# The product of the values first in a step, its copy on the scalar engine, and new places for the norms and the choice of experts

## The diff under test

In every step the value product stands first on PE instead of after the sums, and ACT copies it out of PSUM where DVE did. The transposed inverse sums stand before the outputs. On POOL the second norm moves from the end of a step to the start of the next; the first norm's scaling moves from POOL to DVE, which does its statistics behind the maxima. DVE makes the choice of experts and the placing behind the second norm's statistics. At the start the key and value weights are split first, and the query weights in two halves. In the diff below, the hunks left out hold only the renumbered counts of the weight semaphore.

```diff
@@ -49,8 +49,9 @@
 TURNS = [((-1, stage, k), 0, bank) for stage, k, bank in
          (("x0", 0, 5), ("x0", 1, 4), ("k0", 0, 6), ("k0", 1, 7), ("q0", 0, 5), ("q0", 1, 4), ("x0", 2, 6), ("x0", 3, 7))]
 for _j in range(TB):
+    TURNS += [((_j, "value", 0), 0, 4)]
     TURNS += [((_j, "probsT", k), 1, (7, 5, 4, 6)[k]) for k in range(4)]
-    TURNS += [((_j, "outT", 0), 1, 7), ((_j, "sumT", 0), 1, 5), ((_j, "value", 0), 0, 4),
+    TURNS += [((_j, "sumT", 0), 1, 5), ((_j, "outT", 0), 1, 7),
               ((_j, "normT", 0), 3, 6), ((_j, "proj", 0), 2, 4), ((_j, "router", 0), 3, 6)]
     if _j == 2:
         TURNS += [((_j, "rank", 0), 2 * TB, 4)]
@@ -347,6 +348,13 @@
             WEIGHTS.append((w, wj_raw[:, n * KC * C:(n + 1) * KC * C],
                             hi[:, :, :].rearrange("p k n -> p (k n)"), lo[:, :, :].rearrange("p k n -> p (k n)")))
+        wq_raw = wj_raw[:, 0:KC * C].rearrange("p (k n) -> p k n", k=KC)
+        SPLITS = [(0, *WEIGHTS[0][1:])]
+        for i in range(2):
+            half = slice(i * C // 2, (i + 1) * C // 2)
+            SPLITS.append((1, wq_raw[:, :, half], wq_hi[:, :, half], wq_lo[:, :, half]))
+        SPLITS.append((2, *WEIGHTS[2][1:]))
+
         def wait_filled(eng, g, j, stage, part=0):
             eng.wait_ge(filled[turns.bank(stage, part)], nth(g, j, stage, part))
@@ -592,10 +600,10 @@
                 pe.wait_ge(S["ctx_split"], 1)
                 for i in range(2):
                     keys(take(0, -1, "k0", i), HALVES[i], 0, HT)
-                pe.wait_ge(S["w_split"], 2)
                 for j in range(2):
                     wait_emptied(pe, 0, -1, "x0", j)
                 for i in range(2):
+                    pe.wait_ge(S["w_split"], 2 + i)
                     queries(take(0, -1, "q0", i), HALVES[i], 0, HT)
                 for j in range(2, 4):
                     pe.wait_ge(S["xn1_ready"], j + 1)
@@ -621,6 +629,10 @@
                 tok = slice(j * SEQ, (j + 1) * SEQ)
                 if there(g, j, 0):
+                    b = take(g, j, "value")
+                    product(bank(b, SEQ), [((ctx_hi[:, tok], ctx_lo[:, tok]), (wkv_hi[:, C:2 * C], wkv_lo[:, C:2 * C]))]).then_inc(filled[b], 1)
+                if there(g, j, 0):
+
                     for i in range(2):
                         if not (is_first(g) and j == 0):
                             pe.wait_ge(S["exp_done"], 2 * (t - 1) + i + 1)
@@ -649,6 +661,14 @@
                         mm.then_inc(filled[b], 1)
                 if there(g, j, 1):
+                    pe.wait_ge(S["rinv_spread"], t)
+                    b = take(g, j, "sumT")
+                    for m in range(KC):
+                        mm = pe.transpose(psum[:, b, m * SEQ:(m + 1) * SEQ], rinv_wide[:, 4 * m:4 * m + 4, :].rearrange("s h d -> s (h d)"),
+                                          ident[0:SEQ, 0:SEQ])
+                    mm.then_inc(filled[b], 1)
+                if there(g, j, 1):
+
                     wait_emptied(pe, g, j - 1, "value")
                     b = take(g, j, "outT")
                     for m in range(KC):
@@ -658,18 +678,6 @@
                             mm = pe.matmul(psum[r * HD:(r + 1) * HD, b, m * SEQ:(m + 1) * SEQ], v_sb[:, (j + 1) % 2, h * HD:(h + 1) * HD],
                                            probsT[:, h, :], start=True, stop=True)
                     mm.then_inc(filled[b], 1)
-                if there(g, j, 1):
-
-                    pe.wait_ge(S["rinv_spread"], t)
-                    b = take(g, j, "sumT")
-                    for m in range(KC):
-                        mm = pe.transpose(psum[:, b, m * SEQ:(m + 1) * SEQ], rinv_wide[:, 4 * m:4 * m + 4, :].rearrange("s h d -> s (h d)"),
-                                          ident[0:SEQ, 0:SEQ])
-                    mm.then_inc(filled[b], 1)
-                if there(g, j, 0):
-
-                    b = take(g, j, "value")
-                    product(bank(b, SEQ), [((ctx_hi[:, tok], ctx_lo[:, tok]), (wkv_hi[:, C:2 * C], wkv_lo[:, C:2 * C]))]).then_inc(filled[b], 1)
                 def normT():
                     if there(g, j, 3):
@@ -848,17 +857,18 @@
                                ACT.Copy).then_inc(emptied[b], 1)
             def first_front():
+                weights_hi(0)
                 for j in range(2):
                     x_hi(0, -1, "x0", j, turns.bank("x0", j))
-                weights_hi(0)
+                weights_hi(1)
+                weights_hi(2)
                 for i in range(2):
                     evacuate(0, -1, "k0", i, kT, HALVES[i], 0, HT)
-                weights_hi(1)
                 for i in range(2):
                     evacuate(0, -1, "q0", i, qT, HALVES[i], 0, HT)
                 for j in range(2, 4):
                     x_hi(0, -1, "x0", j, turns.bank("x0", j))
-                weights_hi(2)
+                weights_hi(3)
             def body(g):
                 if is_first(g):
@@ -872,6 +882,10 @@
                         wait_filled(act, g, j, "sumT")
                         act.activation(rinvT[:, :], bank(b, P, GT), ACT.Copy).then_inc(emptied[b], 1)
+                    if there(g, j, 0):
+                        b = turns.bank("value")
+                        wait_filled(act, g, j, "value")
+                        act.activation(v_sb[:, j % 2, :], bank(b, SEQ), ACT.Copy).then_inc(emptied[b], 1)
                     if there(g, j, 1):
                         for i in range(4):
@@ -1027,13 +1041,6 @@
                 pool.wait_ge(S[made_sem], 2 * n - 1)
                 pool.tensor_tensor(rs[:, slot, 1:2], rs[:, slot, 0:1], neg_half[:, :], ALU.pow).then_inc(S[made_sem], 1)
-            def norm1(j, n):
-                inverse_root(mv1, rs1, j % 2, "stats1", "rstd1_made", n)
-                pool.wait_ge(S["rstd1_made"], 2 * n)
-                settled(pool)
-                pool.tensor_scalar(xn1[:, j, :], x_in[:, j, :], mv1[:, j % 2, 0:1], rs1[:, j % 2, 1:2],
-                                   ALU.subtract, ALU.mult).then_inc(S["xn1_ready"], 1)
-
             def split_context(n, g, half):
                 at, to = half * HT, (half + 1) * HT
@@ -1063,10 +1070,10 @@
                 pool.wait_ge(S["ids_moved"], n)
             for j in range(2):
-                norm1(j, j + 1)
+                inverse_root(mv1, rs1, j % 2, "stats1", "rstd1_made", j + 1)
             split_context(1, 0, 0)
             for j in range(2, 4):
-                norm1(j, j + 1)
+                inverse_root(mv1, rs1, j % 2, "stats1", "rstd1_made", j + 1)
             def body(g):
                 for j in range(TB):
@@ -1077,16 +1084,21 @@
                         pool.wait_ge(S["rinv_made"], t)
                         settled(pool)
                         pool.tensor_copy(rinv_wide[:, :, :], rinv[:, :].unsqueeze(2).to_broadcast([SEQ, HEADS, HD])).then_inc(S["rinv_spread"], 1)
+                    if there(g, j, 3):
+                        inverse_root(mv2, rs2, (j + 1) % 2, "stats2", "rstd2_made", t - 2)
+                        if there(g, j, 5):
+                            wait_filled(pool, g, j - 2, "normT")
+                            pool.wait_ge(xn2_stored[(j + 1) % 2], 16 * (2 * g + (j - 3) // 2))
+                        pool.wait_ge(S["rstd2_made"], 2 * (t - 2))
+                        settled(pool)
+                        pool.tensor_scalar(xn2[:, (j + 1) % 2, :], x1[:, (j + 1) % 2, :], mv2[:, (j + 1) % 2, 0:1], rs2[:, (j + 1) % 2, 1:2],
+                                           ALU.subtract, ALU.mult).then_inc(S["xn2_ready"], 1)
                     if j == 0 and before(g, NG):
                         split_context(2 * g + 2, g, 1)
                     if j == 2 and before(g, NG - 1):
                         split_context(2 * g + 3, g + 1, 0)
                     if before(g, NG - 1):
-                        if is_first(g):
-                            wait_filled(pool, 0, -1, "x0", j)
-                        else:
-                            wait_filled(pool, g - 1, j, "xT")
-                        norm1(j, t + TB + 1)
+                        inverse_root(mv1, rs1, j % 2, "stats1", "rstd1_made", t + TB + 1)
                     if routes(g - 1) and before(g, NG + 1):
                         if j == 0:
                             if isinstance(g, int) and g == 3:
@@ -1095,15 +1107,6 @@
                                 move_ids(g - 3)
                         if j < 3:
                             scatter(g - 2, ITEMS[3 * j:3 * j + 3])
-                    if there(g, j, 2):
-                        inverse_root(mv2, rs2, j % 2, "stats2", "rstd2_made", t - 1)
-                        if there(g, j, 4):
-                            wait_filled(pool, g, j - 1, "normT")
-                            pool.wait_ge(xn2_stored[j % 2], 16 * (2 * g + j // 2 - 1))
-                        pool.wait_ge(S["rstd2_made"], 2 * (t - 1))
-                        settled(pool)
-                        pool.tensor_scalar(xn2[:, j % 2, :], x1[:, j % 2, :], mv2[:, j % 2, 0:1], rs2[:, j % 2, 1:2],
```

(55 more changed lines are left out.)

## What the kernel has to compute

```python
x = x + xattn(layernorm(x), ctx)      # 16 heads of 32; q = x Wq', k,v = ctx Wkv'; causal softmax; Wout
x = x + ffn(layernorm(x))
# ffn: router = xf @ gate_w.T; probs = softmax(router); top 2 of 8 experts
#      expert: silu(x fc1') * (x fc2') @ proj'   (352 wide), weighted by its probability
#      shared: silu(x s1') * (x s2') @ proj_s'   (1408 wide), times sigmoid(x g')
```

## The kernel as it stood

| what | before |
|---|---|
| median of the timed runs | 1706.62 us |
| the profiled execution: own time / span | 1700.25 us / 1698.3 us |
| PE busy over the span | 1586.1 us (93%) |
| DVE, ACT, POOL busy over the span | 51%, 35%, 36% |
| 100 to 200 us: PE, DVE, ACT, POOL busy | 95.1, 62.3, 67.3, 46.6 us of 100 |
| 300 to 400 us: PE, DVE, ACT, POOL busy | 95.0, 65.0, 64.8, 60.6 us of 100 |
| 0 to 42.5 us: PE, DVE, ACT, POOL busy | 20.1, 17.0, 12.9, 21.8 us of 42.5 |

### One profiled run, no edit

One profiled execution on the slowest core, in us unless ns is written; L12 is line 12 of the kernel. 1 busy time (PEld: TensorE's weight loads), 2 busy tenths in 40 slices (PEclk: granted clock), 3 DMA queues, 4 the chain that ended last, 5 costly groups with the idle time before them and its releaser, 6 DMA issues.

```text
span 1698.3 us, 31215 instructions
## 1 busy us (share of the span) xinstructions
PE 1586.1 (93%) x11004; PEld 1345.1 (79%) x11004; DVE 864.2 (51%) x1660; ACT 595.1 (35%) x1913; POOL 615.7 (36%) x536
## 2 busy tenths in 40 slices
PE   4899999999981799999999999999999999999998
PEld 4787787787761699999999997888888888888886
DVE  3556666666645566676766665442222323232332
ACT  3766666666641233333333333321111111111111
POOL 5344556556445565555555560201010000000010
PEclk9999999999985899999999999999999999999999
DMA  4222233322221666666666664412030203021110
GB/s 150 75 83 80 84 88 89 88 81 70 65 63 28 220 233 244 232 248 242 255 238 240 238 238 168 143 68 88 13 101 24 99 25 99 25 93 31 50 50 25
DMA packets 82462, 202.67 MB, mean 119 GB/s; under 512 B 37424, under 2 KB 38448, under 8 KB 77648
## 3 DMA queue, kind: packets, MB, share of 16 engines
q1 hardware_dynamic: 70208, 168.44, 29.1%
q0 software_dynamic: 12176, 33.20, 6.0%
HBM read 153.64 MB, written 47.97 MB: 119 GB/s over the span
## 4 chain that ended last, share of the span: by engine, by line
PE 62%; DVE 3%; issue 2%; ACT 1%; DMA 0%; DVEq 0%; POOL 0%; ACTq 0%
PE psum L558 40%; PE psum L819 13%; PE psum L769 8%; PE psum L742 1%; DVE wj_lo L1443 1%; DVE h_c L1433 1%; ACT hc_hi L939 0%; DVE hc_lo L1438 0%; DVE gT_lo L1424 0%; DMA xg<-normed_dram,job_ids 0%; DVE nT_lo L1453 0%; DVE base L1519 0%; DVE ws_lo L1448 0%; ACT ws_hi L943 0%; POOL lists_dram L1053 0%
## 5 line engine op out<-in xcount | busy, mean ns | idle before, releaser
L1165 POOL DMA_INDIRECT routed<-expert_out_dram,slot_b x56 | 55.9, 997 | 575.3 <-DVE slot_b L1505 384.3
L558 PE MATMUL psum<-nT_hi,ws_hi 128*128 128x512 f32 x616 | 243.5, 395 | 3.5 <-DVE nT_lo L1453 3.5
L558 PE MATMUL psum<-nT_hi,ws_lo 128*128 128x512 f32 x616 | 245.0, 398 | 0.0
L558 PE MATMUL psum<-nT_lo,ws_hi 128*128 128x512 f32 x616 | 244.4, 397 | 0.0
L1492 DVE TENSOR_TENSOR h_s<-psum,silu_s 128x512 f32<-128x512 f32 x77 | 53.3, 692 | 364.5 <-PE psum L558 364.5
L558 PE MATMUL psum<-gT_hi,wj_hi 128*128 128x256 f32 (+1 forms) x840 | 233.9, 278 | 1.2 <-DVE gT_lo L1424 1.2
L558 PE MATMUL psum<-gT_hi,wj_lo 128*128 128x256 f32 (+1 forms) x840 | 233.6, 278 | 0.0
L558 PE MATMUL psum<-gT_lo,wj_hi 128*128 128x256 f32 (+1 forms) x840 | 233.5, 278 | 0.0
L1127 POOL TENSOR_SCALAR wj_hi<-wj_raw 128x2816 fp32r<-128x2816 f32 x68 | 137.0, 2031 | 145.8 <-PE psum L769 98.0
L891 ACT ACTIVATE probs<-psum,minus_max 112x112 f32<-112x112 f32 x512 | 176.8, 433 | 4.5 <-DVE minus_max L1242 4.5
L1443 DVE TENSOR_TENSOR wj_lo<-wj_raw,wj_hi 128x2816 fp32r<-128x2816 f32 x70 | 170.3, 2434 | 2.7 <-ACT wj_hi L975 2.7
(11 more groups left out here) (193 smaller groups left out, 3395.2 us busy)
## 6 DMA issues: line engine op xcount, KB each, us to landing
wj_raw<-in_w_experts SPq DMA_DIRECT2D x35, 2176.0 KB, 8.7
expert_out_dram<-y_c SPq DMA_DIRECT2D x35, 512.0 KB, 2.7
wj_raw<-in_w_shared SPq DMA_DIRECT2D x11, 768.0 KB, 4.4
x_in<-in_x SPq DMA_DIRECT2D x32, 224.0 KB, 3.8
x_res<-in_x SPq DMA_DIRECT2D x32, 224.0 KB, 3.0
x_dram<-x SPq DMA_DIRECT2D x32, 224.0 KB, 2.3
normed_dram<-xn SPq DMA_DIRECT2D x32, 224.0 KB, 3.2
normedT_dram<-xn2T SPq DMA_DIRECT2D x32, 224.0 KB, 3.8
```

The costliest lines, as they stand in the source:

```text
L558: mm = pe.matmul(out_ap, u, v, start=(n == 0), stop=(n == last))
L1165: pool.indirect_dma_start(out=routed[:, b % 2, c, :], out_offset=None, in_=expert_out_dram, in_offset=bass.IndirectOffsetOnAxis(ap=slot_b[ ...
```

## Measured

Run time went down by 2.5%.

| what | before | after |
|---|---|---|
| median of the timed runs | 1705.55 us | 1664.23 us (1659.77 to 1666.27) |
| ratio of the times, 95% interval | | 0.9753 [0.9728, 0.9778] |
| the profiled execution: own time / span | 1700.25 / 1698.3 us | 1659.77 / 1658.0 us |
| PE busy over the span | 93% | 95% |
| 300 to 400 us: PE, weight loads, ACT, POOL busy, of 100 | 95.0, 80.0, 64.8, 60.6 us | 99.8, 86.8, 75.4, 49.5 us |

The change gains 41 us, and the forecast of 1683 us with a range of 1674 to 1694 us missed it. First the waits of PE from 0 to 700 us after the change, against the earlier trace rows (columns: total us, times, longest). A mark of three dots stands for lines left out.

The account below looks back on a forecast made before the run. The prediction took PE, busy about 95 of 100 us in attention, as the bound, so only its waits could be won. Sum: 1706.6 - 20 (bank) - 7 (start) + 2 (low clock) + 2 (drain) = 1683.6 us; predicted 1683, range 1674 to 1694.

Parts of the forecast that it names:

- The wait for the bank: Steady steps: the projection waits for bank 4, filled by the value product and emptied late by DVE; all 20 us go.
- The other moves only shift slack: Attention steps: sums before outputs, second norm earlier and choice later only shift slack on DVE and POOL; no time counted.
- The start: Start-up: faster norms and weights split by halves take back about 7 of 22 us of PE waits, less 2 us.
- the low clock: Start-up: PE's first products run at the low clock, an estimated 2 us off the start's gain.
- The drain: Drain: PE already waits 8.1 us for the choice, which now stands behind the statistics; 2 us added.
- The strongest way to slower: First norm's scaling: DVE blocks on POOL's inverse root, PE loses 1 us net in 30 steps, about 1712 us; slower 0.04.

## Afterwards

### Why the forecast had the direction and missed the size

The main cause of the measured gain is the wait of the projection for the PSUM bank of the values. With the value product first and copied by ACT, and nothing else changed, the kernel took 1677.72 us, 0.9851 of the kernel before: about 25 of the 41 us. Leaving that copy on DVE, ahead of the maxima, gave 1676.46 us, so it is the place in the order that pays, and ACT's free time was not needed.

The forecast gave the steady part 20 us, the start 5 and the drain a loss of 2. The two traces gave them 28.9, 8.7 and 6.1 us.

**The wait for the bank, put at 20 us: right mechanism, size too small.** The prediction said that the projection waits until DVE has copied the values out of its bank, and that the whole wait, 20.0 us in 30 times, would go. It took this price from the row of waits. Over 24 middle steps the row gives 16.1 us, and those steps became 21.9 us shorter with the value product alone. The profile starts an idle time at the drawn end of the matmuls before: four transposes are drawn 0.55 us long, though the next product starts 0.31 us after them if nothing holds it. The 0.24 us between, in each of 24 waits, are the missing 5.8 us. The Trainium skill states, in Perfetto Trace Analysis, section "Tensor Engine Instruction (MATMUL, LD_WEIGHTS)", that the end that the profiler gives to a TensorE instruction is an estimate from its size and an access delay, not an observation. This case's trace agrees, by the same 0.55 against 0.31 us.

**"The other moves only shift slack": missed for the sums.** With all moves the steps fell by a further 3 us in 24 (329.7 to 326.7 us). With the transposed sums put back behind the outputs, and all else as after the change, they took 329.6 us. So the order of the sums made these 3 us, and the choice, the norms and the statistics together nothing. In front, the sums cover the last copies of the probabilities, a wait that the row of PE never named and only the weight loads showed (0.28 us a step, 6.7 us in the 24 steps before). The kernel's own time did not confirm it, at 1660.61 us against 1664.23. The choice's new place mattered only together with that of the statistics: with the choice alone put back in the kernel after, from 240 us on one step in four took 14.34 to 14.50 us in place of 13.44, as the router waited for DVE's copy, and the ratio rose from 0.9753 to 0.9783, with intervals that overlap.

**The start, put at 7 us less 2: too small.** The prediction said that PE's waits for norms and weights would give back 7 us, less 2 for the low clock. The first scores came 8.7 us earlier. The queries start 10.0 us earlier, as the high part of the key weights no longer queues on ACT behind x, and the query weights are split as they land. With the old splits and the faster norms the first scores stood at 31.1 us, so the splits give about 6.4 us and the norms 2.3, each within some 1.5 us. The low clock cost less than the 2 us allowed: the queries took 8.1 us (14.06 to 22.16) against 7.6 us before (24.10 to 31.70). Before, too, about the first half of them ran at the lower level: their starts lie 0.21 us apart, and 0.11 us later.

**The drain, put at 2 us worse: wrong sign.** The prediction feared that the choice, now behind the statistics, would come later for the rank product that waits for it. That wait stayed (8.1 us before, 7.9 after), and the drain fell from 53.1 to 47.0 us. The value product alone brought it to 49.7 us, in part because that product and its wait now stand ahead of the last scores, where the drain is cut (1.3 us before). The choice moved alone, in the kernel before, gave 52.1 us: PE's wait for the last second norm fell from 6.6 to 4.7 us, since the sum x no longer queues on DVE behind half of the choice, and the wait for the projection's input rose from 1.8 to 4.1 us. With the choice put back in the kernel after, both waits were as before and the drain still 47.0 us. So the choice's place makes nearly no difference to the drain, and for the last 2.7 us the cause stays open. POOL's new order cannot be told from the rest: PE's wait for the spread of the inverse sums was 3.00 us before, 1.88 with the value product alone and 1.57 after. And PE did its work in the drain faster, at a mean granted clock of 0.70 before, 0.72 with the value product alone and 0.78 after; with the choice put back it was 0.73, and the drain no longer.

The sum, by the two traces: 28.9 us in the steady part, 8.7 at the start, 6.1 in the drain, less 1.9 us of longer waiting for the first gather and 1.5 us in the later stages, 40.3 in all. The strongest way to slower, DVE held up by the inverse root from POOL so that PE waits 1 us more a step, did not occur: in the 24 steps DVE waited 5.7 us for it in 23 times, at most 0.4, and PE waited 0.6 us in all, for other things. In the step at 311 us the second norm's copy ended at 313.26 us, 1.5 us ahead of the router.

### What to carry to other kernels

On a nearly full engine price a repeated wait by the distance between two starts, less that distance where nothing waits, and not by the idle time that the profile puts before an instruction. When a product's bank is handed on late, first ask whether the product can stand earlier; which engine copies it may not matter. A move that only shifts slack still has to be laid out against every consumer behind it: on DVE the statistics in their new place and the choice in its old one made the router wait, and neither did so without the other.

### What the runs showed of the hardware

The same scaling of 112 x 512 numbers by two columns took 2.08 us on POOL and 0.55 us on DVE (medians of 32 each). While DVE worked beside it one POOL instance was recorded at 4.21 us (the fourth norm at 21.79 us, before), and a 0.66 us subtraction on POOL took 1.84 us after the change, at 8.86 us; what stretched them was not isolated. In the kernel with the old weight splits, matmuls of 224 columns started 0.21 us apart from 432 to 435 us, at a granted clock of 0.50 (1.2 GHz), and 0.11 us apart from 436 us on, at 1.00 (2.4 GHz). From 16 to 28 us of the kernel before, the profile's row says 1.00 though the same products started 0.21 us apart, so at the start it is the distance that tells the level.

That stretch from 432 us followed a wait of 1.3 us for the router, behind 4.5 us in which DVE stood idle with no instruction of the kernel named as the cause. 14 products ran at half clock (3.1 us), and the step took 16.27 us against 13.11 us in the kernel after. Such long steps came near the end of the steady part in some of the traces and not in others. What starts them, and how much of the spread between runs of one kernel they make (1659.77 to 1666.27 us after the change), was not isolated.
